# One maximum and one exponential per head in a second attention, and routing links on other slots

**Profile.** How to read it: one execution, slowest core, us unless ns; L and a number is a source line. 1 busy time by engine, 2 the same in 40 slices (tenths; PEclk the granted TensorE clock), 3 DMA queues, 4 the chain that set the end, 5 groups by cost and what they waited for, 6 DMA issues and landing times.

```text
span 567.4 us, 11762 instructions
## 1 busy us (share of the span) xinstructions
PE 522.8 (92%) x3801; PEld 395.9 (70%) x3801; DVE 409.5 (72%) x1103; ACT 341.2 (60%) x605; POOL 332.1 (59%) x422
## 2 busy tenths in 40 slices
PE   7898888989999999999888898988899999999996
PEld 6665555668888888887555555655678888888884
DVE  4677785676688687567778897888377686676663
ACT  3776864754555646565557777666855655555553
POOL 5766784477677786787231115042398676776663
PEclk9998996998999999999789999989999999999999
DMA  7475870443543234336442525310434344354340
GB/s 183 154 242 164 249 244 2 78 106 93 96 116 117 100 124 124 87 107 208 163 130 80 149 71 169 94 39 2 76 95 124 92 141 120 102 138 127 102 139 20
DMA packets 48550, 67.60 MB, mean 119 GB/s; under 512 B 6625, under 2 KB 18930, under 8 KB 48498
## 3 DMA queue, kind: packets, MB, share of 16 engines
q1 hardware_dynamic: 45392, 66.47, 40.3%
q10 hardware_dynamic: 3106, 0.48, 0.5%
HBM read 53.56 MB, written 13.37 MB: 118 GB/s over the span
## 4 chain that ended last, share of the span: by engine, by line
PE 58%; ACT 8%; DVE 3%; issue 3%; POOL 3%; DMA 2%; SPq 1%; POOLq 0%; DVEq 0%; ACTq 0%
PE bank L961 16%; PE bank L963 15%; PE bank L962 15%; ACT PT L844 6%; PE bank L1083 3%; PE bank L1115 2%; PE bank L1138 2%; DVE MEXP L1521 2%; DMA head_rows<-PHI 1%; PE bank L1098 1%; PE bank L1026 1%; PE bank L981 1%; POOL XN L612 1%; POOL KS L720 1%; PE bank L1199 1%
## 5 line engine op out<-in xcount | busy, mean ns | idle before, releaser
L720 POOL TENSOR_TENSOR KS<-PT,QS 128x512 fp32r<-128x512 f32 x144 | 186.0, 1292 | 89.2 <-ACT QS L943 81.8
L938 ACT ACTIVATE bank<-bank 128x512 f32<-128x512 f32 x128 | 74.7, 583 | 104.8 <-PE bank L963 104.3
L1619 DVE TENSOR_TENSOR PT<-CS,bank 128x512 f32<-128x512 f32 x128 | 87.8, 686 | 57.6 <-PE bank L963 57.6
L961 PE MATMUL bank<-XH,WH 128*128 128x512 f32 (+1 forms) x288 | 115.4, 401 | 0.0
L963 PE MATMUL bank<-XH,WL 128*128 128x512 f32 (+1 forms) x288 | 112.8, 392 | 0.0
L962 PE MATMUL bank<-XL,WH 128*128 128x512 f32 (+1 forms) x288 | 112.7, 391 | 0.0
L1521 DVE TENSOR_REDUCE MEXP<-bank 128x4 f32<-128x1024 f32 x64 | 78.3, 1224 | 22.3 <-PE bank L1083 21.6
L1624 DVE TENSOR_TENSOR PT<-PT,bank 128x512 f32<-128x512 f32 x128 | 88.1, 688 | 8.7 <-ACT bank L938 0.6
L943 ACT ACTIVATE QS<-PT 128x512 fp32r<-128x512 f32 x144 | 90.1, 626 | 4.5 <-DVE PT L1624 4.1
L844 ACT ACTIVATE PT<-bank 128x1024 f32<-128x1024 f32 x64 | 65.7, 1027 | 40.5 <-PE bank L1115 40.3
L1138 PE MATMUL bank<-PT,V 128*32 128x256 f32 (+1 forms) x1024 | 65.5, 376 | 1.0 <-DVE PT L1497 0.6
(11 more groups left out here) (195 smaller groups left out, 794.9 us busy)
## 6 DMA issues: line engine op xcount, KB each, us to landing
CS<-combine_rows SPq DMA_DIRECT2D x128, 256.0 KB, 3.3
head_rows<-HP SPq DMA_DIRECT2D x28, 256.0 KB, 3.6
QS<-head_rows SPq DMA_DIRECT2D x28, 256.0 KB, 2.8
KS<-head_rows SPq DMA_DIRECT2D x28, 256.0 KB, 3.0
head_rows<-PHI SPq DMA_DIRECT2D x14, 256.0 KB, 3.8
out_dram<-X SPq DMA_DIRECT2D x4, 256.0 KB, 3.7
stage<-in_L_ffn_gate_w_dram SPq DMA_DIRECT2D x5, 192.0 KB, 3.6
stage<-in_L_ffn_up_w_dram SPq DMA_DIRECT2D x5, 192.0 KB, 3.9
```

Source lines behind the costliest of these rows:

```text
L720: pool.tensor_tensor(GL[:, (u - 1) % 3, :], GG[:, (u - 1) % 3, :], GH[:, (u - 1) % 3, :].bitcast(f32), ALU.subtract).then_inc(F.gl, 1)
L938: act.activation(TH[:, u, :] if u < SHARED else G[u % 3][:, :], G[u % 3][:, :], ACT.Silu).then_inc(F.th, 1)
L961: pe.matmul(out, wh, vh, start=start, stop=False)
L1619: dve.tensor_tensor(ab, CS[:, e % CBUFS, :], U[u % 3][:, :], ALU.mult).then_inc(F.b, 1)
```

**Old kernel.**

| | before |
|---|---|
| median of three runs | 571.46 us (570.1 to 572.79) |
| the profiled execution's own time | 569.11 us |
| its span in the profile | 567.4 us |
| busy: TensorE (PE), VectorE (DVE), ScalarE (ACT), GpSimd (POOL) | 92%, 72%, 60%, 59% |
| granted TensorE clock, mean | 0.968 of full speed |
| first and last score products of the second attention | 269.4 and 394.2 us |
| VectorE busy of 15 us, from 300, 330, 360, 375 us on | 12.31, 13.00, 12.85, 13.95 us |
| granted clock from 270, 285, 300 us on, 15 us each | 0.68, 0.87, 1.00 |

**Reference program.**

```python
x = x + linear_attention(layernorm(x), ...)     # 16 heads of 8, elu + 1 features, causal
x = x + ffn(layernorm(x), ...)
x = x + softmax_attention(layernorm(x), ...)    # the second attention
x = x + ffn(layernorm(x), ...)

# softmax_attention, 16 heads of 8, 256 tokens per sequence
q, k, v = split(x @ Wqkv.T + bqkv)
attn = softmax(q @ k.T / sqrt(8))
out = (attn @ v) @ Wo.T + bo

# ffn: 16 experts of 128 in 4 groups, 2 shared ones
scores = sigmoid(x @ router_w.T);  s = scores + bias
group_score = sum of the two best s of each group;  keep the two best groups
topk_idx = top 4 of s in them;  tw = scores there, normalised, times 2.5
y = sum_e tw_e * down_e(silu(gate_e x) * up_e x) + shared experts
```

**Change tried.** In the second attention, the maximum of a pair of heads (one operation, 128 x 1024) becomes one operation per head (128 x 512), and so does the exponential. The semaphores `mx` and `ex` count heads instead of pairs, and TensorE waits for them head by head. The first routing maximum (16 operations on VectorE) is cut into two parts, 1 and 8; routing parts of the first attention's last slots and of the first chunk's units in each mixture stand up to two slots or units later and, in those units, one by one; the routing weights of the first attention move from slot 32 to slot 34; one weight conversion moves from slot 28 to 25.

```diff
@@ -304,12 +304,12 @@
         ITEMS = SLOTS * CHUNKS
         PAIRS = ITEMS // 2
 
-        PIECE_SLOTS = [9, 9, 10, 12, 12, 13, 15, 15, 17, 17, 19, 19, 23, 23, 24, 25, 28, 30]
-
-        POOL_ROUTE_SLOTS = [{24: (0,), 26: (2,), 28: (3,), 29: (5,), 31: (7,)},
+        PIECE_SLOTS = [9, 9, 10, 12, 12, 13, 15, 15, 17, 17, 19, 19, 23, 23, 24, 25, 25, 30]
+
+        POOL_ROUTE_SLOTS = [{24: (0,), 26: (2,), 28: (3,), 30: (5,), 32: (7,)},
                             {27: (0,), 28: (2,), 29: (3,), 31: (5,), 32: (7,)}]
-        DVE_ROUTE_SLOTS = [{26: (1,), 27: (2, 3), 28: (4, 5), 30: (6,)},
-                           {28: (1,), 29: (2, 3), 30: (4, 5), 32: (6,)}]
+        DVE_ROUTE_SLOTS = [{25: (1,), 26: (8,), 27: (2, 3), 29: (4, 5), 31: (6,)},
+                           {28: (1, 8), 29: (2, 3), 30: (4, 5), 32: (6,)}]
         NORM0_STATS = {2: 2, 8: 3}
         NORM0_POWER = {1: 1, 5: 2, 9: 3}
         NORM0_SCALE = {2: (1, range(CT)), 6: (2, range(CT)), 10: (3, range(CT // 2)), 11: (3, range(CT // 2, CT))}
@@ -317,7 +317,7 @@
         NORM0_LOW = {4: 1, 9: 2, 13: 3}
 
         LINKS = 18
-        WEIGHTS_SLOT = [32, 34]
+        WEIGHTS_SLOT = [34, 34]
         ROUTER_SLOT = [22, 26]
 
         def router_bank(k, c):
@@ -337,10 +337,10 @@
 
         LATE_UNITS = {2: (0, 1), 3: (2,), 4: (3, 4, 5), 5: (6, 7, 8, 9), 6: (10, 11, 12), 7: (13, 14), 8: (15, 16), 9: (17,)}
 
-        POOL_ROUTE_AT = {False: {4: (0,), 5: (2,), 7: (3,), 9: (5,), 11: (7,)},
+        POOL_ROUTE_AT = {False: {4: (0,), 7: (2,), 9: (3,), 11: (5,), 13: (7,)},
                          True: {0: (0,), 2: (2,), 4: (3,), 6: (5,), 8: (7,)}}
-        DVE_ROUTE_AT = {False: {5: (1,), 6: (2, 3), 8: (4, 5), 10: (6,)},
-                        True: {1: (1,), 3: (2, 3), 5: (4, 5), 7: (6,)}}
+        DVE_ROUTE_AT = {False: {6: (1,), 7: (8,), 8: (2,), 9: (3,), 10: (4,), 11: (5,), 12: (6,)},
+                        True: {1: (1, 8), 3: (2, 3), 5: (4, 5), 7: (6,)}}
         WEIGHTS_UNIT = {False: 14, True: 10}
         STATS_AT = {9: (0, 1), 10: (2, 3)}
         APPLY_AT = {13: (0, 1), 14: (2, 3)}
@@ -838,11 +838,11 @@
                         return
                     if x == 1 and i == 0:
                         act.wait_ge(FF[0].gl, UNITS * CHUNKS)
-                    act.wait_ge(A.s2[x], 2 * i + 2)
                     if i >= 2:
                         act.wait_ge(A.pv, i - 1)
-                    act.activation(PT[:, i % 2, 2 * x:2 * x + 2, :], S4[:, 2 * x:2 * x + 2, :], ACT.Exp,
-                                   scale=SOFTMAX_SCALE).then_inc(A.ex[x], 1)
+                    for h in (2 * x, 2 * x + 1):
+                        act.wait_ge(A.s2[x], 2 * i + h % 2 + 1)
+                        act.activation(PT[:, i % 2, h, :], S4[:, h, :], ACT.Exp, scale=SOFTMAX_SCALE).then_inc(A.ex[x], 1)
 
                 def output():
 
@@ -1072,11 +1072,11 @@
                         pe.wait_ge(A.qr[j], READ_A + 32 * (cc + 1))
                     if i == 0:
                         pe.wait_ge(FF[0].gg, UNITS * CHUNKS - 1)
-                    if i >= 3 - x:
-                        pe.wait_ge(A.ex[x], i - 2 + x)
-                    elif i:
-                        pe.wait_ge(A.mx[x], i)
                     for h in (2 * x, 2 * x + 1):
+                        if i >= 3 - x:
+                            pe.wait_ge(A.ex[x], 2 * (i - 3 + x) + h % 2 + 1)
+                        elif i:
+                            pe.wait_ge(A.mx[x], 2 * (i - 1) + h % 2 + 1)
                         r = slice(32 * h, 32 * h + 3 * HD)
                         for t in range(2):
                             o = SEQ * b + P * t
@@ -1089,7 +1089,7 @@
                     if not 0 <= i < ITEMS:
                         return
                     for x in range(2):
-                        pe.wait_ge(A.mx[x], i + 1)
+                        pe.wait_ge(A.mx[x], 2 * (i + 1))
                     if i:
                         pe.wait_ge(A.q2, i)
                     else:
@@ -1104,11 +1104,11 @@
                         return
                     cc, j, b = item(i)
                     pe.wait_ge(A.q2, i + 1)
-                    if i + 2 - x < ITEMS:
-                        pe.wait_ge(A.mx[x], i + 3 - x)
-                    else:
-                        pe.wait_ge(A.ex[x], i)
                     for h in (2 * x, 2 * x + 1):
+                        if i + 2 - x < ITEMS:
+                            pe.wait_ge(A.mx[x], 2 * (i + 2 - x) + h % 2 + 1)
+                        else:
+                            pe.wait_ge(A.ex[x], 2 * (i - 1) + h % 2 + 1)
                         r = slice(32 * h, 32 * h + 3 * HD + 1)
                         for t in range(2):
                             o = SEQ * b + P * t
@@ -1125,8 +1125,8 @@
                         pe.wait_ge(A.mk, 2 * i + 2)
                         pe.wait_ge(A.fb, 2 * i + 2)
                     else:
-                        pe.wait_ge(A.ex[0], i + 1)
-                        pe.wait_ge(A.ex[1], i + 1)
+                        pe.wait_ge(A.ex[0], 2 * (i + 1))
+                        pe.wait_ge(A.ex[1], 2 * (i + 1))
                     if i % SLOTS == 0:
                         pe.wait_ge(A.vd, cc + 1)
                     if b == 0 and i:
@@ -1277,8 +1277,8 @@
                             pe.wait_ge(A.fb, 2 * ITEMS)
                             pe.wait_ge(s_wl, UNITS)
                         else:
-                            pe.wait_ge(A.ex[0], ITEMS)
-                            pe.wait_ge(A.ex[1], ITEMS)
+                            pe.wait_ge(A.ex[0], 2 * ITEMS)
+                            pe.wait_ge(A.ex[1], 2 * ITEMS)
                     if u == 2 and not prev:
                         pe.wait_ge(A.ot, PAIRS)
                         pe.wait_ge(A.cb, 1)
@@ -1435,7 +1435,10 @@
                     dve.wait_ge(s_pc, 9)
                     after(3)
                     dve.memset(route_junk[:, :], 0.0)
-                    for t in range(CT * GROUPS):
+                    for t in range(CT * GROUPS // 2):
+                        dve.max(out=TOP[:, t, :], in_=SB8[:, t, :])
+                if part == 8:
+                    for t in range(CT * GROUPS // 2, CT * GROUPS):
                         i = dve.max(out=TOP[:, t, :], in_=SB8[:, t, :])
                     link(4, i)
                 if part == 2:
@@ -1514,12 +1517,13 @@
 
                     if not 0 <= i < ITEMS:
                         return
-                    dve.wait_ge(A.s1[x], 2 * i + 2)
                     if i >= 2:
                         dve.wait_ge(A.mt, i - 1)
-                    top = MEXP[:, i % 2, :, :].rearrange("p t (h c) -> p h t c", h=4)[:, 2 * x:2 * x + 2, :, 3 * HD]
-                    dve.tensor_reduce(top, S4[:, 2 * x:2 * x + 2, :].rearrange("p h (t k) -> p h t k", t=2),
-                                      AX.X, ALU.max).then_inc(A.mx[x], 1)
+                    for h in (2 * x, 2 * x + 1):
+                        dve.wait_ge(A.s1[x], 2 * i + h % 2 + 1)
+                        top = MEXP[:, i % 2, :, 32 * h + 3 * HD]
+                        dve.tensor_reduce(top, S4[:, h, :].rearrange("p (t k) -> p t k", t=2), AX.X, ALU.max)\
+                           .then_inc(A.mx[x], 1)
 
                 def queries_with_maxima(i):
```

**Forecast.** The second attention was taken as bound by strict ScalarE-TensorE alternation, VectorE close behind. Saving 0.15 us on about 26 items gave 4 us, earlier maxima up to 1 more, routing zero: 566.8 us, 8 in 10 between 562 and 572.

**Effect.** The kernel now needs 1.5% less time.

The changed kernel took 563.25 us, median of four runs (562.28 to 564.27), beside 572.12 us for the kernel before (four runs, 570.1 to 573.88). The ratio is 0.9848, 95% interval 0.981 to 0.9887: 1.5% faster. The profiled execution took 562.28 us, its span is 560.5 us, and the mean granted TensorE clock is 0.983, where the profile before has 567.4 us and 0.968.

The account below looks back on a forecast made before the run.

Parts of the forecast that it names:

- the routing was put at zero: Routing links moved off crowded slots in the first attention and the units: forecast zero, give or take 1.5 us.
- The gap between exponentials: Second attention, end of one exponential to start of the next, twice per item: 0.80 us forecast to become 0.50.
- ScalarE's price: Second attention: two exponentials of about 0.60 us, 1.20 per pair instead of 1.03, so 0.17 us more.
- VectorE's price: Second attention: maxima per head add up to 0.30 us of VectorE work per item, 3.37 in all, binding partly.
- The sum for the second attention: 3.43 us per item, 0.15 less, for about 26 of 32 items: 4 us; earlier maxima starts up to 1 more.
- The strongest way to the other side: VectorE's extra work meets full slots, maxima come late, later routing links hold first units: 575 us; slower had chance 0.16.

**Why the prediction was right on the side and wrong on the cause.**

The main cause of the gain is the routing, not the second attention. With all the routing edits alone the kernel took 564.79 us beside 571.76 before (ratio 0.9892), with one maximum and one exponential per head alone 571.37 us (ratio 1.001). The forecast was 566.8 us with a range from 562 to 572, the time 563.25; it came near by luck, for a reason that isn't the one it gave.

**The step that failed first: the routing was put at zero, give or take 1.5 us.** It gave 7.0 us by the medians (ratio 0.9836 to 0.9947, 3.0 to 9.4 us). Two waits were there to be read in the kernel before. In slot 28 of the first attention VectorE stood 2.66 us for a routing link of GpSimd that was queued behind a weight conversion, the mask product of the next item stood behind it, and TensorE waited 1.84 us; it had 20 matmuls in 4 us there and 52 after the change. It also ran at half clock from 87.5 to 97.8 us, a fall that began before this wait. The kernel before needed 9.44 us between two instructions of this stretch, the changed one 4.79. In the sixth unit of the first mixture TensorE waited 2.1 us for a product that GpSimd had queued behind another link and some normalising, and half clock followed for 3.4 us; the changed kernel gained 3.1 us there. The first attention's new slots alone gave ratio 0.9946, the units' new places alone 0.995. The forecast looked only at the second attention in detail, and treated moved routing as a cost that might be delayed, not as a wait that might vanish.

**The gap between exponentials was forecast to shrink from 0.80 to 0.50 us; it is 0.72** (medians over all gaps: 0.82 before, 0.73 after). In a traced half item the second head's first score product still starts only 0.05 us after the second exponential ends. Then come the two products that the next exponential needs: the three starts are 0.105 and 0.193 us apart, the last product takes 0.273, and about 0.1 us passes until ScalarE starts, 0.67 us from the first of these starts. The four matmuls that were taken out of the gap had run beside the others: in the kernel before two heads' products start 6 ns apart and each takes 0.379 us. That they had cost little is read from these starts.

**ScalarE's price was forecast at 0.17 us per pair; it is 0.06.** Two operations of 0.600 us take 1.085 together, since the second starts 0.493 after the first, where one exponential over both took 1.025. The Trainium skill, "ScalarE: Activation LUTs", section "What ACT_TABLE_LOAD costs", says that back-to-back activations overlap by about 93 ns; this trace shows 104 ns in the median of its 64 pairs. The forecast had added two full durations.

**VectorE's price was forecast at up to 0.30 us per item.** It is 82.2 - 78.3 = 3.9 us over 32 items, 0.12 per item, for the same reason. VectorE did not become the limit: it has no part in the chain of waits from 322 to 333 us, though it was busy for 14.03 of 15 us.

**The sum for the second attention, 4 us or more, was wrong.** Half an item went from 1.84 us in the median (1.03 for the exponential, 0.82 for the gap) to 1.82 (1.09 and 0.73), and the stretch from the first exponential to the last pair's from 125.0 to 124.7 us. Over six traces with one operation per two heads this stretch took 125.0 to 125.8 us, over three with one per head and waits by head 124.7 to 126.6: no gain that shows. The early start of the first head's products is of little use: in about half of the half items the loop still closes through the second head, which waits for its own exponential; the score products of the two heads, which had started 6 ns apart, now run one head after the other. TensorE is busy 14.93 of 15 us, where it was 13.37, with no more matmuls. That the waits by head do carry something is shown by the kernel that keeps one operation per head but lets TensorE wait for both: 575.63 us, 12 us above the changed one, 7.6 us between the two profiled runs. So the split costs about what its early starts give back.

**The strongest way to the other side did not come.** It was that later routing links hold the first units and VectorE's maxima come late, for 575 us. In the first mixture's sixth unit TensorE waited 0.6 us where it had waited 2.1, and the second mixture's length is the same in both traces within 0.1 us.

What stays open is the size of the clock's part. Moving the conversion alone removes the wait of slot 28 and took 563.98 and 566.59 us in two series of runs; the first attention's slots, which contain that move, took 568.28 us and still had half clock from 87.8 to 98.0 us in the trace. Of the 4.7 us gained in that stretch, 2.9 are the difference between two kernels with the same instructions there, one at half clock (7.69 us) and one at full clock (4.79 us). All three traces with VectorE's wait of about 2.66 us (the kernel before, the one with nothing but the operations per head changed, the one with nothing but the units' routing moved) have 10.2 us at half clock beginning between 87.5 and 90.5 us; of the seven without that wait one has it. So the wait and the low clock go together in these traces, but which brings the other isn't shown. Mean granted clocks of the changed kernel's executions are 0.971 to 0.983, those of the kernel before 0.941 to 0.971 in 50 further executions. Why the clock stays full there in one kernel and falls in its close relative isn't shown by these runs. Whether the full change is faster than its routing alone (0.9848 and 0.9892, intervals overlap) isn't settled either.

**What to carry to other kernels.**

When a change moves small side work along with its main edit, look in the trace for a long idle time with no visible releaser on an engine that takes part in a cross-engine chain, and see what stands ahead of the awaited link in the other engine's queue. Either clear that queue or ask one step later; here either took the wait away.

When operations are split so that a consumer can start early, look at which part closes the loop: here, in about half of the cases, the last head's exponential did, as before. And look whether the consumer's parts had been running side by side.

**What the runs showed of the hardware that was not expected.**

In slot 28 a TensorE wait of 1.84 us and 10.2 us at half clock cost 4.7 us together, and the clock fell first, 0.84 us before that wait. A fall at one place is not a fixed property of a schedule. Two kernels with the same instructions up to there had the same TensorE waits from 79 to 87.5 us, 1.0, 1.0, 0.94 and 0.44 us: in the one with the first attention's new slots alone the clock then fell to half for 10.2 us, in the one with the whole change, but TensorE waiting for both heads of a half, it stayed full. It also stayed full in the kernel with all routing moved, behind a wait of 1.7 us.

The score products of two heads (24 rows of the array each) start faster together. Issued 6 ns apart, all four had started in 0.23 us (329.43 to 329.66 in the kernel before); with the second head waiting for its exponential they took 0.49 us (325.72 to 326.21 in the changed one).
